# A graph layer pair on eight cores: new places in the order of jobs, side passes and unit steps

**Profile.** How to read it: one execution, slowest core, us unless ns; L and a number is a source line. 1 busy time by engine, 2 the same in 40 slices (tenths; PEclk the granted TensorE clock), 3 DMA queues, 4 the chain that set the end, 5 groups by cost and what they waited for, 6 DMA issues and landing times.

```text
span 196.1 us, 4003 instructions; the slowest of 8 cores (194.0 to 196.1 us)
## 1 busy us (share of the span) xinstructions
PE 184.2 (94%) x1322; PEld 149.0 (76%) x1322; DVE 161.8 (83%) x523; ACT 134.2 (68%) x294; POOL 92.4 (47%) x108
## 2 busy tenths in 40 slices
PE   7679999999999999999999999999999999999850
PEld 7567787767768668688878696766878999979850
DVE  1257899989999999697999999998682879996873
ACT  4379996987989989664668885997951232484533
POOL 1028948675665235720615253779900110367164
PEclk9999999999999999999999999999999999999997
DMA  5896973000000000000000300000000000000023
GB/s 129 230 356 184 289 212 105 3 0 0 3 2 0 0 0 3 0 5 2 2 0 0 110 0 5 0 0 3 0 0 3 2 0 0 3 2 0 3 81 133
DMA packets 8422, 9.17 MB, mean 47 GB/s; under 512 B 1361, under 2 KB 7122, under 8 KB 8402
## 3 DMA queue, kind: packets, MB, share of 16 engines
q1 hardware_dynamic: 8402, 8.92, 15.0%
HBM read 7.87 MB, written 1.05 MB: 45 GB/s over the span
## 4 chain that ended last, share of the span: by engine, by line
PE 76%; issue 8%; DVE 5%; DMA 4%; ACT 3%; POOL 3%; SPq 0%; POOLq 0%; ACTq 0%
PE turned_bank L886 16%; PE out_bank L909 14%; PE job_bank L876 13%; PE job_bank L665 9%; PE job_bank L667 9%; PE job_bank L666 9%; DMA adjacent<-in_W_qk_dram 4%; PE job_bank L736 2%; PE job_bank L738 1%; PE job_bank L737 1%; POOL rstd L1376 1%; PE turned_bank L909 1%; DVE hop L1307 1%; POOL edge L547 1%; ACT mask_in L1029 1%
## 5 line engine op out<-in xcount | busy, mean ns | idle before, releaser
L1396 POOL TENSOR_TENSOR probs<-probs,row_inv 128x512 f32<-128x512 f32 x32 | 33.9, 1062 | 34.9 <-DVE row_inv L1176 34.8
L1167 DVE CUSTOM_DVE_ANT_0 probs<-job_bank,column_bias,row_neg_scale 128x512 f32<-128x512 f32 x64 | 46.8, 747 | 2.9 <-issue 2.9
L1102 ACT ACTIVATE probs<-probs,exp_bias 128x512 f32<-128x512 f32 x64 | 45.6, 714 | 1.8 <-DVE exp_bias L1167 1.7
L1185 DVE TENSOR_TENSOR turned<-turned_bank,edge_sent 128x512 f32<-128x512 f32 x64 | 41.2, 682 | 2.8 <-PE turned_bank L886 1.3
L886 PE MATMUL turned_bank<-ident,probs 128*128 128x128 f32 x256 | 34.1, 276 | 0.0
L886 PEld LDWEIGHTS turned_bank<-ident,probs 128*128 128x128 f32 x256 | 28.5, 141 | 7.3 <-issue 5.5
L1110 ACT ACTIVATE probs<-probs,row_inv 128x512 f32<-128x512 f32 x32 | 23.0, 718 | 6.8 <-DVE row_inv L1176 6.5
L909 PE MATMUL out_bank<-turned,value 128*64 128x256 f32 x192 | 22.7, 384 | 0.0
L1376 POOL TENSOR_TENSOR rstd<-var,neg_half 128x1 f32<-128x1 f32 (+1 forms) x12 | 7.8, 651 | 23.2 <-DVE var L1195 23.2
L909 PEld LDWEIGHTS out_bank<-turned,value 128*64 128x64 f32 x192 | 13.0, 137 | 7.2 <-issue 1.5
L547 POOL TENSOR_TENSOR edge<-edge,adjacent 128x512 f32<-128x512 f32 x8 | 10.4, 1294 | 15.4 <-ACT edge L1057 15.4
(11 more groups left out here) (210 smaller groups left out, 484.1 us busy)
## 6 DMA issues: line engine op xcount, KB each, us to landing
adjacent<-in_adj_t_dram SPq DMA_DIRECT2D x4, 512.0 KB, 9.5
x_turned<-in_x_t_dram SPq DMA_DIRECT2D x4, 256.0 KB, 6.2
adjacent<-in_W_qk_dram SPq DMA_DIRECT2D x4, 256.0 KB, 7.2
mix<-in_x_dram SPq DMA_DIRECT2D x2, 512.0 KB, 5.0
edge<-in_W_v_dram SPq DMA_DIRECT2D x1, 512.0 KB, 9.8
hop<-in_L_gnn_W_out_dram SPq DMA_DIRECT2D x1, 512.0 KB, 11.4
out_dram<-y SPq DMA_DIRECT2D x1, 512.0 KB, 3.0
out_dram<-adjacent SPq DMA_DIRECT2D x4, 128.0 KB, 1.9
```

The lines of the kernel that those rows point to most:

```text
L1102: nc.scalar.activation(half, half, ACT.Exp, bias=exp_bias[:, u % STATS:u % STATS + 1], scale=-1.0, accum_out=row_sum[:, i:i + 1]).then_inc ...
L1167: nc.vector.tensor_tensor_reduce(out=unit_probs(s, u), in0=bank[plan.bank["score", u]][:, :], in1=column_bias[:, :], scale=row_neg_scale[: ...
L1185: nc.vector.tensor_tensor(turned[:, u % 2, :, i * P:(i + 1) * P], turned_bank[u % 2][:, :].rearrange("p (j i) -> p j i", j=NT), receivers( ...
L1396: nc.gpsimd.tensor_tensor(half, half, row_inv[:, i:i + 1].broadcast_to([P, N]), ALU.mult).then_inc(probs_written[u % NT].sem, 1)
```

**Timings so far.**

| | before |
|---|---|
| median of three runs | 197.75 us (197.0 to 198.48) |
| profiled execution, its own time | 197.84 us |
| span of the profile (slowest core) | 196.1 us, cores 194.0 to 196.1 |
| TensorE busy | 184.2 us (94%) |
| VectorE busy | 161.8 us (83%) |
| ScalarE busy | 134.2 us (68%) |
| GpSimd busy | 92.4 us (47%) |
| chain that ended last | PE 76%, issue 8%, DVE 5%, DMA 4%, ACT 3%, POOL 3% |

**Computes.**

```python
qkv = (x @ W_qkv).reshape(B, N, HEADS, 3, DIM_HEAD)
attn = softmax(where(m2, q @ k.T * scale, -big)) * 0.33
attn = attn + 0.33 * adj + 0.33 * exp(-dist)          # dist is adj here
x = layernorm(x + (attn @ v) @ W_out + b_out)
Xw = x @ Wv + bv
e = leaky_relu(Xw @ aw[:d, 0] [None, :] + (Xw @ aw[d:, 0])[:, None] + ab, 0.2)
t = adj * exp(e);  t = t / (sum(t, -1) + 1e-12)
H = x @ Wk[0] + bk[0] + (t @ x) @ Wk[1] + bk[1] + (t @ t @ x) @ Wk[2] + bk[2]
out = layernorm(x + relu(H))
```

**Patch.** Only the numbers in the tables of places and lags change. No pass, product, tile, buffer or semaphore is added or taken away, and `RING`, the split of passes over the engines and the code that reads the tables are as they were. The core of the diff, by table:

```diff
 BEFORE_JOBS = [
-    (15.954, "mask_rows", 0, 2.232), (22.55, "query", 0, 4.819), (23.564, "key", 0, 7.978)]
+    (10.204, "mask_rows", 0, 4.047), (13.834, "key", 0, 0.984), (21.415, "query", 0, 7.668)]
 
 BEFORE_SIDE = [
-    (1.75, "x_split", 0), (7.551, "x_split", 1), (10.262, "mask_cast", 0), (17.882, "weights", 0),
-    (29.665, "weights", 1)]
+    (1.508, "x_split", 0), (4.275, "x_split", 1), (9.085, "mask_cast", 0), (9.64, "weights", 0),
+    (12.3, "weights", 1)]
 
 FIRST_JOBS = [
-    (0.578, "key", 1, 2.118), (2.592, "query", 1, 0.114), (4.258, "query", 2, 1.662), (4.51, "value", 0, 3.394),
...
+    (0.066, "query", 1, 0.576), (1.984, "key", 1, 0.675), (4.511, "query", 2, 0.887), (5.137, "value", 0, 1.471),
...
 FIRST_SIDE = [
-    (0.392, "weights", 2), (0.648, "edge_exp", 0), (1.338, "edge_sum", 0), (1.641, "pair_masks", 0),
-    (1.923, "edge_mask", 0), (2.158, "weights", 3), (2.505, "weights", 4), (5.319, "edge_sum", 1),
...
+    (0.238, "edge_sum", 0), (0.395, "edge_exp", 0), (0.457, "weights", 2), (0.582, "weights", 3),
+    (1.015, "pair_masks", 0), (2.086, "hop_constants", 0), (2.188, "weights", 4), (5.83, "edge_sum", 1),
...
 LAST_JOBS = [
...
-    (11.169, "source_score", 0, 2.334), (11.666, "late_diffuse1", 2, 3.026), (11.987, "late_diffuse1", 3, 4.653),
-    (12.704, "hop12", 0, 5.099), (13.333, "hop12", 1, 5.258), (13.675, "hop12", 2, 4.971),
...
+    (13.629, "source_score", 0, 1.608), (16.519, "hop12", 0, 1.606), (16.943, "late_diffuse1", 2, 0.685),
+    (17.445, "late_diffuse1", 3, 0.491), (18.314, "hop12", 1, 0.837), (18.758, "hop12", 2, 1.473),
...
 LAST_SIDE = [
...
-    (13.677, "edge_score", 0), (13.727, "alpha_exp", 0), (14.051, "late_moments1", 0), (14.204, "edge_score", 1),
-    (14.309, "edge_score", 2), (14.356, "alpha_exp", 1), (14.513, "late_normalize1", 0), (14.843, "edge_score", 3),
...
+    (12.441, "late_hop1_split", 1), (14.964, "late_moments1", 0), (15.122, "alpha_mult", 1),
+    (15.588, "edge_score", 0), (15.673, "edge_score", 1), (15.993, "edge_score", 2), (16.104, "alpha_exp", 0),
+    (16.464, "alpha_exp", 1), (16.8, "edge_score", 3), (17.155, "alpha_mult", 2), (17.98, "late_moments1", 1),
...
 UNITS_FIRST = [
-    (0.094, "score", 0), (0.105, "score", 2), (0.749, "max", 0), (1.135, "max", 1), (1.702, "max", 2),
-    (2.365, "max", 3), (2.815, "inverse", 0), (3.316, "exp", 0), (3.445, "exp", 1), (3.762, "inverse", 1),
...
+    (0.291, "score", 0), (0.673, "score", 2), (0.872, "max", 0), (0.876, "max", 1), (1.019, "max", 2),
+    (2.345, "max", 3), (3.121, "inverse", 0), (3.72, "exp", 0), (4.134, "exp", 1), (4.206, "inverse", 1),
...
 WEIGHS_FIRST = [
-    (13.73, 0), (14.083, 1), (21.483, 2), (22.592, 3), (29.337, 4), (29.877, 5), (35.793, 6), (36.139, 7)]
+    (14.492, 0), (15.805, 1), (22.669, 2), (23.634, 3), (29.597, 4), (31.361, 5), (36.562, 6), (36.782, 7)]
```

More of the change, by code:

```diff
@@ L44 @@
-    (5.955, "att_product", 0, 2.125), (7.561, "value", 1, 1.518), (9.687, "key", 2, 1.295),
-    (10.031, "value", 2, 2.214), (11.139, "value", 3, 1.919), (16.314, "query", 3, 1.902), (19.15, "key", 3, 2.365),
-    (25.209, "key", 0, 2.313), (25.537, "query", 0, 3.745)]
+    (0.066, "query", 1, 0.576), (1.984, "key", 1, 0.675), (4.511, "query", 2, 0.887), (5.137, "value", 0, 1.471),
+    (6.089, "value", 1, 2.077), (6.602, "value", 2, 1.902), (8.745, "value", 3, 3.555),
+    (9.333, "att_product", 0, 2.332), (11.632, "key", 2, 4.379), (18.056, "query", 3, 1.694),
@@ L48 @@
+    (19.332, "key", 3, 3.936), (25.566, "key", 0, 2.679), (27.852, "query", 0, 2.334)]
 FIRST_SIDE = [
-    (0.392, "weights", 2), (0.648, "edge_exp", 0), (1.338, "edge_sum", 0), (1.641, "pair_masks", 0),
-    (1.923, "edge_mask", 0), (2.158, "weights", 3), (2.505, "weights", 4), (5.319, "edge_sum", 1),
-    (5.725, "edge_exp", 1), (6.683, "hop_constants", 0), (7.22, "edge_mask", 1), (7.244, "edge_exp", 2),
-    (7.834, "edge_exp", 3), (8.943, "edge_sum", 2), (9.833, "edge_mask", 2), (10.57, "setup_hop12", 0),
@@ L53 @@
[L53 to L57, removed]
@@ L59 @@
-SECOND_JOBS = [
[L60 to L65, removed]
@@ L67 @@
-SECOND_SIDE = [
[L68 to L79, removed]
@@ L81 @@
-LAST_JOBS = [
-    (0.155, "late_hop12", 0, 3.739), (0.268, "late_hop12", 1, 4.215), (0.635, "late_hop12", 2, 4.111),
-    (2.249, "late_hop12", 3, 3.12), (3.39, "out_product", 0, 2.901), (3.447, "out_product", 1, 3.768),
[9 rows of a table removed]
-LAST_SIDE = [
-    (3.59, "head_split", 2), (5.777, "head_half", 0), (6.261, "head_half", 1), (6.663, "stats0", 0),
-    (6.83, "moments0", 0), (8.299, "normalize0", 0), (8.484, "stats0", 1), (8.845, "moments0", 1),
-    (9.557, "alpha_mult", 0), (9.653, "normalize0", 1), (9.861, "late_hop1_split", 0), (9.885, "late_hop1_split", 1),
-    (13.677, "edge_score", 0), (13.727, "alpha_exp", 0), (14.051, "late_moments1", 0), (14.204, "edge_score", 1),
-    (14.309, "edge_score", 2), (14.356, "alpha_exp", 1), (14.513, "late_normalize1", 0), (14.843, "edge_score", 3),
-    (15.208, "alpha_mult", 1), (16.583, "alpha_split", 0), (16.713, "alpha_mult", 2), (17.745, "alpha_exp", 2),
-    (18.084, "alpha_low", 0), (18.219, "alpha_low", 1), (18.58, "alpha_split", 1), (18.733, "alpha_low", 2),
-    (19.386, "alpha_exp", 3), (19.719, "alpha_split", 2), (19.774, "alpha_mult", 3), (20.053, "alpha_low", 3),
[7 rows of a table removed]
@@ L111 @@
-UNITS_FIRST = [
-    (0.094, "score", 0), (0.105, "score", 2), (0.749, "max", 0), (1.135, "max", 1), (1.702, "max", 2),
-    (2.365, "max", 3), (2.815, "inverse", 0), (3.316, "exp", 0), (3.445, "exp", 1), (3.762, "inverse", 1),
[L114 to L117, removed]
@@ L119 @@
-UNITS_SECOND = [
-    (0.202, "score", 0), (0.24, "score", 2), (1.528, "max", 0), (1.531, "max", 1), (3.009, "exp", 0),
-    (3.062, "exp", 1), (3.187, "inverse", 0), (3.211, "max", 2), (3.282, "inverse", 1), (3.338, "max", 3),
-    (3.821, "scale", 0), (3.988, "scale", 1), (4.072, "exp", 2), (4.649, "turn", 0), (4.806, "turn", 1),
-    (4.871, "exp", 3), (5.017, "inverse", 2), (5.222, "inverse", 3), (6.036, "scale", 2), (6.36, "scale", 3),
-    (6.725, "take", 0), (7.138, "turn", 2), (7.174, "take", 1), (7.184, "turn", 3), (8.635, "take", 2),
-    (8.735, "take", 3)]
+    (0.238, "edge_sum", 0), (0.395, "edge_exp", 0), (0.457, "weights", 2), (0.582, "weights", 3),
@@ new lines @@
+    (1.015, "pair_masks", 0), (2.086, "hop_constants", 0), (2.188, "weights", 4), (5.83, "edge_sum", 1),
+    (6.206, "edge_exp", 1), (6.267, "edge_mask", 0), (7.328, "edge_exp", 2), (7.332, "edge_mask", 1),
+    (10.007, "edge_sum", 2), (10.059, "edge_exp", 3), (10.373, "edge_mask", 2), (10.527, "edge_sum", 3),
+    (10.616, "setup_out", 0), (12.043, "edge_mask", 3), (13.521, "keep_value", 0), (14.18, "setup_out", 1),
+    (14.409, "pair_masks", 4), (15.702, "setup_out", 2), (18.39, "setup_hop0", 0), (19.405, "add_bias", 0),
@@ new lines @@
+    (20.132, "head_split", 0), (21.699, "x_split", 0), (22.46, "add_bias", 1), (23.374, "x_split", 1),
+    (25.768, "add_bias", 2), (26.574, "setup_out", 3), (27.088, "setup_hop0", 1), (27.271, "head_split", 1),
+    (28.333, "add_bias", 3), (30.942, "setup_hop12", 0), (31.717, "setup_hop12", 1)]
+SECOND_JOBS = [
+    (0.382, "value", 0, 1.299), (2.26, "query", 1, 2.124), (4.121, "value", 1, 0.523), (5.702, "key", 1, 2.238),
+    (5.993, "out_product", 0, 2.173), (8.816, "value", 2, 1.506), (10.606, "value", 3, 3.287),
+    (12.035, "out_product", 1, 0.37), (13.329, "x1_transpose", 0, 1.326), (14.01, "query", 2, 1.543),
+    (14.403, "key", 2, 2.136), (16.571, "x1_transpose", 1, 1.034), (17.831, "hop0", 0, 1.783),
+    (18.786, "hop0", 1, 0.911), (19.502, "query", 3, 0.917), (19.996, "hop0", 2, 0.313), (20.302, "hop0", 3, 0.126),
+    (21.082, "source_score", 0, 1.344), (23.989, "key", 3, 0.548)]
@@ new lines @@
+SECOND_SIDE = [
+    (0.203, "head_split", 2), (0.698, "edge_exp", 0), (2.021, "edge_mask", 0), (2.113, "edge_exp", 1),
+    (2.19, "edge_sum", 0), (5.319, "edge_exp", 2), (5.418, "edge_mask", 1), (5.482, "edge_sum", 1),
+    (6.331, "head_split", 3), (6.502, "edge_mask", 2), (8.478, "edge_sum", 2), (8.711, "stats0", 0),
+    (9.43, "edge_exp", 3), (9.863, "moments0", 0), (11.403, "edge_mask", 3), (11.553, "normalize0", 0),
+    (11.613, "edge_sum", 3), (12.685, "stats0", 1), (12.884, "moments0", 1), (14.167, "normalize0", 1),
+    (17.804, "head_split", 0), (19.357, "add_bias", 0), (19.997, "keep_value", 0), (22.769, "edge_score", 0),
+    (22.773, "edge_score", 1), (22.838, "edge_score", 2), (23.539, "alpha_exp", 0), (23.646, "alpha_exp", 1),
+    (24.383, "alpha_mult", 0), (24.411, "alpha_split", 0), (24.919, "edge_score", 3), (25.661, "alpha_exp", 2),
+    (25.993, "head_split", 1), (26.005, "alpha_exp", 3), (26.431, "alpha_low", 0), (26.474, "add_bias", 1),
+    (27.039, "alpha_mult", 1), (28.104, "add_bias", 2), (28.219, "add_bias", 3), (29.102, "alpha_split", 1),
+    (29.205, "alpha_mult", 2), (29.558, "alpha_mult", 3), (30.049, "alpha_split", 2), (30.068, "alpha_low", 1),
```

(29 more changed lines are left out.)

**Outcome.**

| | before | changed |
|---|---|---|
| median | 197.0 us of five (196.87 to 198.48) | 217.85 us of five (199.68 to 219.88) |
| ratio | 1 | 1.02, 95% interval 1.0151 to 1.025 |
| spans of cores granted 0.985 or more | 194.8 us in the mean (8 cores) | 194.8 us in the mean (28 cores) |

What follows compares the result with a forecast made beforehand. The prediction took TensorE as the bound, busy without a gap from about 20 to 175 us, so only head and tail could give time: 197.75 - 0.6 - 0.3 = 196.9 us, between 195.0 and 199.2 us.

Steps and rivals of the forecast that it cites:

- the sum: Whole kernel: 197.75 us less 0.6 us at the head and 0.3 us at the tail makes 196.9 us.
- The head, "0.6 us kept": Before the first scores: query pair 1's product fills TensorE's 1.11 us wait; worth at most 1.1 us, 0.6 us kept.
- ScalarE's backlog: From 20 to 30 us: ScalarE has no idle time, so TensorE waits later for first turns; 0.6 of 1.1 us kept.
- The forecast's strongest way to a loss: Key pair 1's eviction falls behind 2.58 us of ScalarE pair masks, stalling TensorE: 200.3 us; over 1% slower given 0.17.
- The tail, "0.3 us": Kernel's end: edge scores precede two late row updates, GpSimd's 0.77 us root changes place; gain 0.3 us.

**Why the prediction was wrong.**

The forecast was 196.9 us, 0.9 us less than the 197.75 us of three executions (197.0 us with two more); measured was a ratio of 1.02, and a median of 217.85 us.

**The main cause.** The median is loss of clock on pairs of cores. In three of the five executions two or four cores were granted a mean clock of about 0.85 and ran 215 to 218 us; in the one that was traced TensorE stood at 0.81 of full speed from about 14 to 177 us. That this comes with the new order and not only with the day is shown by counts: run again beside the kernel before, 8 of 8 executions and 13 of 32 pairs lost the clock, against 4 of 17 and 4 of 68. That it sits in the first two steps is borne out by pairs alone: with the new order there and all else old 15 of 32 lost it, with the old order there and all else new 4 of 32. By executions, 7 of 8 and 4 of 8, with 6 of 11 for the kernel before beside them, that is not settled. What in the new head does it stays open: with query pair 1 back behind the first scores, and so with a pause ahead of them, 8 of 24 pairs still lost it.

Where TensorE has its whole clock the change gave nothing. Cores granted 0.985 or more took 194.8 us in the mean before and after, and 194.7 and 195.3 us when both were run again.

The ratio of 1.02 has another cause, and that one is not shown. It rests on two executions that were ended by single cores, 198.0 us at a mean clock of 0.981 and 200.5 us at 0.976, with all others done by 196.2 and 195.2 us. Such a core was traced in the kernel with the old first two steps and all else new: it had a mean clock of 0.980 and ended 2.8 us behind the mean of the others, about half because its first product started 1.5 us late, behind the mask row, and half because the clock then fell to 0.50 for 3.4 us. The 3 us of the first of the two cores would fit that. The 5.7 us of the second are more than clock: where a traced core with such a fall can be set beside one without it, the fall cost 1.65 us at most. A late landing may be the rest, since in the new order a late adjacency stopped TensorE for 1.0 to 2.3 us on some cores; neither execution was traced. Nor is it shown that such cores come with the new order: of the cores outside the lost pairs, 3 of 68 were under 0.985 in the changed kernel and 3 of 128 in the kernel before that was run beside its second timing.

**The step that failed first: the sum had no term for the clock.** The forecast added up waits and passes, and its rows show a granted clock of 1.00 from 20 to 30 us. Its range of 195.0 to 199.2 us held only what the order of passes can do on a core at full speed.

**The head, "0.6 us kept": it lost 0.6 us.** The forecast put the product of query pair 1 into TensorE's wait ahead of the first scores, took that wait for 1.1 us and kept 0.6 us, because TensorE might wait later instead. The mechanism came: the product filled the wait, and the second W_qk pass fitted into ScalarE's idle time. But the wait was 1.11 us on two of the eight cores and 0.8 to 0.9 us on the others, and the later wait took more than all of it. TensorE waited 1.2 to 1.3 us for key pair 1 on the four cores with the whole clock, and from first product to last weigh they needed 137.5 us against a mean of 136.9. The holder was named wrongly. It was not ScalarE's backlog but VectorE: an 8-column pass, moved early, ran 1.28 us instead of 0.16 behind a GpSimd pass, ahead of the key's low half. With that pass alone put back the wait vanished and up to 0.4 us came back. The forecast's strongest way to a loss, the key's eviction behind the 2.58 us of ScalarE's pair masks, was near in place and wrong in engine and size.

**The tail, "0.3 us".** The forecast took this from edge scores ahead of two late row updates and from GpSimd's root in a new place. It was right in direction and of the right size: from the last weigh to the last diffusion 36.0 us instead of 36.4 in the mean. Which of the moved passes gave it was not tested.

**What bounds the kernel.** The forecast said that TensorE could give back nothing from 20 us on. On cores 0 and 6 of the changed kernel it stayed without a gap from 20 to 30 us; on core 7 the end of the new wait, 0.8 us, fell into that stretch. There was no idle time to win, but a new order could open some ahead of it.

**What to carry to other kernels.**

When an order is changed on a full engine, look not only at the wait that it fills but at the next semaphore on the same banks; a filled wait of 0.8 to 1.1 us came back as one of 1.2 to 1.3 us seven microseconds later. Read a wait on all cores before it is priced: the slowest core of the profile had one of the two longest. The same VectorE pass of 8 columns took 0.16 or 0.17 us with GpSimd idle and 1.25 to 1.29 us beside a GpSimd pass, so look at what GpSimd does before even a tiny pass is put ahead of an eviction that TensorE waits for. On eight cores the slowest core counts: judge an order by spans and clocks of all cores in several executions, and give a forecast a term for the clock and for late landings.

**What the runs showed of the hardware.**

The granted clock fell in three ways. The long one, 0.81, took pairs of cores at once: in the profile of the changed kernel cores 2, 3, 4 and 5, from about 14 to 177 us, while 0, 1, 6 and 7 kept 1.00 until 189 us or later. On core 2 TensorE was busy 4.00 of the 4 us ahead of the fall and almost all through it. The fall did not take a whole die in this trace: each die (cores 0 to 3, 4 to 7) had one pair at 0.81 and one at 1.00. In another execution of the changed kernel all of cores 4 to 7 were granted about 0.85 in the mean.

The short one, to 0.50, was seen behind waits of TensorE, but not behind each. With query pair 1 put back behind the first scores TensorE waited 2.09 us on every core; core 4 fell behind that wait for 6.8 us and core 5 did not. The fall cost core 4 1.65 us from the first product to the last weigh (142.55 against 140.90 us), and nothing on core 0, which fell for 3.4 us. With the new order in the first two steps alone all eight cores fell, for 3.4 or 6.8 us, in a wait of 2.2 to 2.4 us or up to 1.6 us behind it. With the ones columns back core 2 waited 2.25 us and kept 1.00.

The third comes at the end: each of the 64 traced cores was granted 0.50 in the last 1.7 to 5.1 us of its span, with TensorE idle. By an estimate from these times (half of them, over a span of 195 us) this alone takes the mean clock of a core to 0.987 to 0.996.
